# A four-layer graph network on one core: a third one-hot buffer and 22 picked columns in the first pass, product waits in the edge net, gathers without a wait on VectorE's picks

**Trace summary.** The page is one execution under the profiler, slowest core; times in us unless marked ns, Lnnn a source line. Parts: engine busy times, 40 slices in busy tenths (PEclk is TensorE's granted clock), DMA queues, the critical chain, the costliest instruction groups (busy, mean ns, idle before and its releaser), DMA issues.

```text
span 31883.3 us, 352386 instructions
## 1 busy us (share of the span) xinstructions
PE 21495.3 (67%) x127422; PEld 13386.5 (42%) x127422; DVE 15519.5 (49%) x36526; ACT 3582.6 (11%) x8593; POOL 15722.4 (49%) x16226
## 2 busy tenths in 40 slices
PE   4556647777757777756777667777577776777775
PEld 3344434444434444434444422223355555333332
DVE  4445545566545555544665543334344444333333
ACT  4455530000000000000000000000000000000000
POOL 4544444444444444444555555555445555455555
PEclk7677767777767777867888778888677777788887
DMA  3233322222212222212333312222233332111221
GB/s 112 79 89 93 94 70 68 67 67 67 67 44 68 67 66 67 67 44 89 113 115 112 98 50 74 74 74 76 59 94 97 98 97 82 53 55 55 56 56 46
DMA packets 1305716, 2406.10 MB, mean 75 GB/s; under 512 B 382697, under 2 KB 723386, under 8 KB 1295546
## 3 DMA queue, kind: packets, MB, share of 16 engines
q1 hardware_dynamic: 782948, 2196.52, 20.6%
q0 software_dynamic: 519104, 185.62, 5.2%
q10 hardware_dynamic: 1942, 1.42, 0.0%
HBM read 1733.07 MB, written 649.10 MB: 75 GB/s over the span
## 4 chain that ended last, share of the span: by engine, by line
PE 47%; issue 22%; DVE 14%; another core or an unknown queue 11%; DVEq 4%; POOL 1%; DMA 0%; ACT 0%; ACTq 0%; SPq 0%; POOLq 0%
PE psB L783 38%; PE psB L853 5%; DVE Sb L1294 3%; DVE prod L1335 2%; DVE xT L1176 2%; DVE arena L1148 2%; DVEq L1181 1%; PE psA L813 1%; PE psA L841 1%; PE psB L919 1%; DVEq L1205 1%; DVE sub L1182 1%; DVEq L1334 1%; DVE prod L1338 0%
## 5 line engine op out<-in xcount | busy, mean ns | idle before, releaser
L783 PE MATMUL psB<-xp,arena 128*128 128x238 bf16 x56728 | 7992.7, 295 | 4392.7 <-issue 3970.9
L783 PEld LDWEIGHTS psB<-xp,arena 128*128 128x128 fp8e3 x56728 | 5878.8, 107 | 6631.6 <-issue 5618.9
L783 PE MATMUL psB<-ext,arena 128*128 128x308 bf16 (+1 forms) x19712 | 3895.7, 350 | 1434.9 <-issue 1356.5
L555 POOL DMA_INDIRECT gb<-tab1b,srci x2232 | 2232.5, 1000 | 2413.3 <-DVE xT L1176 1082.1
L555 POOL DMA_INDIRECT gb<-tab3b,typi x2356 | 2257.8, 958 | 2339.5 <-DVE xT L1176 1463.5
L555 POOL DMA_INDIRECT gb<-tab1a,srci x2232 | 2237.8, 1003 | 2323.3 <-DVE xT L1176 1059.0
L783 PEld LDWEIGHTS psB<-ext,arena 128*128 128x128 fp8e3 x19712 | 1997.4, 102 | 3274.1 <-issue 1920.6
L555 POOL DMA_INDIRECT gb<-tab2b,srci x2356 | 2222.8, 943 | 1889.2 <-DVE xT L1176 1131.0
L555 POOL DMA_INDIRECT gb<-in_x,srci x1984 | 1883.8, 949 | 2374.1 <-DVE xT L1176 1700.7
L555 POOL DMA_INDIRECT gb<-tab3a,typi x1984 | 1967.4, 992 | 2137.6 <-DVE xT L1176 1309.5
L1335 DVE TENSOR_TENSOR prod<-psB,gb 128x1024 f32<-128x1024 f32 x1612 | 1974.7, 1225 | 2088.2 <-remote 1623.7
(11 more groups left out here) (337 smaller groups left out, 18790.5 us busy)
## 6 DMA issues: line engine op xcount, KB each, us to landing
arena<-oh_d SPq DMA_DIRECT2D x2110, 448.0 KB
hid<-oh_d SPq DMA_DIRECT2D x700, 448.0 KB
oh_d<-arena SPq DMA_DIRECT2D x620, 448.0 KB
ext<-oh_d SPq DMA_DIRECT2D x290, 448.0 KB
S2a<-Sb SPq DMA_DIRECT2D x62, 1404.0 KB
S2b<-Sb SPq DMA_DIRECT2D x62, 884.0 KB
ext<-in_attrT SPq DMA_DIRECT2D x404, 128.0 KB
S3a<-Sb SPq DMA_DIRECT2D x62, 832.0 KB
```

The costliest lines, as they stand in the source:

```text
L555: pool.indirect_dma_start(gb[:, o:o + width], None, table, at(idx[:, t:t + 1])).then_inc(l_gat[k][c % 2], 16)
L783: m = pe.matmul(psB[b][:, o:o + pk.width], pk.onehot(n)[:, g, u * P:(u + 1) * P], pk.part(g).bitcast(BF16), start=g == 0, stop=g == PG - 1)
```

**Timings so far.**

| what | value |
|---|---|
| median of three runs | 31,894.76 us (31,887.02 to 31,906.33) |
| profiled execution, its own time | 31,884.78 us |
| span of the profile | 31,883.3 us |
| mean granted TensorE clock | 0.775 of full speed |
| TensorE matmuls busy | 21,495.3 us (67%) |
| VectorE busy | 15,519.5 us (49%) |
| GpSimd busy | 15,722.4 us (49%) |
| ScalarE busy | 3,582.6 us (11%) |
| chain that ended last | PE 47%, "issue" 22%, DVE 14%, another core or an unknown queue 11% |

**Computes.**

```python
# 1: weighted sum
out = segment_sum(x[src] * edge_weight[:, None] * weight, dst)
x = layernorm(x + clip(x + out + x * self_loop_weight, 0, 1))
# 2: edge network and GRU, two repeats
W = (relu(edge_attr @ w1 + b1) @ w2 + b2).reshape(-1, 16, 16)
for _ in range(2):
    m = einsum('ei,eio->eo', hx[src], W)
    hx = gru(segment_sum(m, dst) / max(degree, 1), hx)
# 3: two attention layers (3 heads, then 1), selu after each
p = exp(leaky_relu(alpha_s[src] + alpha_d[dst]) - max_per_dst)
h = segment_sum(h[src] * p / sum_per_dst(p), dst)
# 4: two relational layers, 8 edge types
for r in range(8):
    out += segment_sum(x[src] * (type == r), dst) / count_r @ W[r]
```

**Patch.** The first pass gets a third one-hot buffer (`spare`), so that coding pair `n` waits on the pick and the store of pair `n - 3`. The number of picked columns `KM` goes from 20 to 22, in the first pass and in the sixth (k = 5, the one that gathers from `tab3a`), and VectorE makes six of the 14 one-hot parts. In the edge net (k = 1, 2) the products rotate over three buffers, and drains are replaced by waits on semaphores. The wait of the gathers on VectorE's kept picks is dropped. Some scratch moves to other tiles.

```diff
-KM = 20
+KM = 22
-OFF = (20, 16, 16, 20, 14, 20, 14)
+OFF = (22, 16, 16, 20, 14, 22, 14)
-NEAR = 5
+NEAR = 6
-LEAD = 4
...
-    return sum(m % KP >= KP - KEPT for m in range(n % 2, n, 2))
+    return sum(m % KP >= KP - KEPT for m in range(n % 3, n, 3))
...
-        PICK = (Pick(0, 16, xp, 24 * PJ, low, all3, groups=one, units=17),
+        PICK = (Pick(0, 16, xp, 24 * PJ, low + spare, all3, groups=one, units=17),
...  gathers
                     for i in range(TC - OFF[k]):
-                        kept = i * OFF[k] // (TC - OFF[k]) - LEAD
-                        if c >= 2 and i % 5 == 0 and kept > 0:
-                            pool.wait_ge(d_keep, PICK[k].call0 + c * OFF[k] + kept)
...  code, on VectorE and on ScalarE
-                if n >= 2:
-                    v.wait_ge(t_pick, 2 * (n - 1))
-                    v.wait_ge(l_kept[n % 2], 16 * kept_before(n))
+                if n >= 3:
+                    v.wait_ge(t_pick, 2 * (n - 2))
+                    v.wait_ge(l_kept[n % 3], 16 * kept_before(n))
...  net_pass
-                pr = [prod[:, i * 1024:(i + 1) * 1024].rearrange("p (t o i) -> p t o i", t=4, o=16) for i in range(2)]
+                groups = TC // 4
+                pr = [t.rearrange("p (t o i) -> p t o i", t=4, o=16) for t in (prod[:, 0:1024], prod[:, 1024:2048], arena[:, 2816:3840])]
...
                         v.wait_ge(t_weight, NG * rep + g + 1)
-                        v.drain()
-                        m = v.tensor_tensor(pr[i % 2], psB[g % 2][:, :].rearrange("p (t o i) -> p t o i", t=4, o=16),
+                        if i >= 3:
+                            v.wait_ge(d_message, (NCH * rep + c) * (groups - 1) + i - 2)
+                        m = v.tensor_tensor(pr[i % 3], psB[g % 2][:, :].rearrange("p (t o i) -> p t o i", t=4, o=16),
                                             bc(gv[:, 4 * i:4 * i + 4, :], 2, 16), ALU.mult).then_inc(d_product, 1)
                         if i:
-                            v.tensor_reduce(msg[:, 4 * i - 4:4 * i, :], pr[(i - 1) % 2], AX.X, ALU.add)
-                    v.drain()
-                    v.tensor_reduce(msg[:, TC - 4:TC, :], pr[(TC // 4 - 1) % 2], AX.X, ALU.add).then_inc(d_gbfree, 1)
+                            v.wait_ge(d_product, NG * rep + g)
+                            v.tensor_reduce(msg[:, 4 * i - 4:4 * i, :], pr[(i - 1) % 3], AX.X, ALU.add).then_inc(d_message, 1)
+                    v.wait_ge(d_product, NG * rep + (c + 1) * groups)
+                    v.tensor_reduce(msg[:, TC - 4:TC, :], pr[(groups - 1) % 3], AX.X, ALU.add).then_inc(d_gbfree, 1)
```

More of the change, by code:

```diff
@@ L267, in gnn_program @@
         l_key = [sem(f"l_key{i}") for i in range(2)]
-        l_kept = [sem(f"l_kept{i}") for i in range(2)]
+        l_kept = [sem(f"l_kept{i}") for i in range(3)]
         l_oh = [sem(f"l_oh{i}") for i in range(3)]
@@ L280, in gnn_program @@
             sem(f"d_{n}") for n in ("first", "zero", "key16", "find", "count", "cum", "ends"))
-        d_code, d_keep, d_row, d_typed, d_gbfree, d_sum, d_product, d_xe, d_zz = (
-            sem(f"d_{n}") for n in ("code", "keep", "row", "typed", "gbfree", "sum", "product", "xe", "zz"))
+        d_code, d_keep, d_row, d_typed, d_gbfree, d_sum, d_product, d_message, d_xe, d_zz = (
+            sem(f"d_{n}") for n in ("code", "keep", "row", "typed", "gbfree", "sum", "product", "message", "xe", "zz"))
         d_fix, d_fixexp, d_fixrow, d_input, d_evac, d_mid, d_act, d_block, d_stage, d_nodes = (
@@ L306, in gnn_program @@
         key_i = Sb[:, 0:KT].bitcast(I32)
-        k16 = Sb[:, 4 * KT:4 * KT + KT // 2].bitcast(F16)
+        k16 = prod[:, 0:KT // 2].bitcast(F16)
         W0 = 256
@@ L389, in keep_onehots @@
                 if i >= KP - KEPT:
-                    sp.dma_start(oh_d[c % 2][c // 2 * KEPT + i - KP + KEPT], pk.flat(n)).then_inc(l_kept[n % 2], 16)
+                    sp.dma_start(oh_d[c % 2][c // 2 * KEPT + i - KP + KEPT], pk.flat(n)).then_inc(l_kept[n % 3], 16)
                 if n + 2 < pk.last:
@@ L439, in stream @@
                 elif k == 1:
-                    for i in range(2):
-                        sp.wait_ge(l_kept[i], 16 * kept_before(NCH * KP + i))
+                    for n in range(NCH * KP, NCH * KP + 3):
+                        sp.wait_ge(l_kept[n % 3], 16 * kept_before(n))
                 if k:
@@ L654, in code @@
                     a.wait_ge(l_key[n % 2], 16 * (n // 2 + 1))
-                    if n >= 2:
-                        a.wait_ge(t_pick, 2 * (n - 1))
-                        a.wait_ge(l_kept[n % 2], 16 * kept_before(n))
+                    if n >= 3:
+                        a.wait_ge(t_pick, 2 * (n - 2))
+                        a.wait_ge(l_kept[n % 3], 16 * kept_before(n))
                     for g in range(NEAR, PG):
@@ L709, in scalar_program @@
             for k in range(7):
+                if k == 1:
+                    a.wait_ge(l_kept[2], 16 * sum(m % KP >= KP - KEPT for m in range(2, NCH * KP, 3)))
                 if k in (1, 2):
@@ L1099, in pick_keys @@
             def pick_keys():
-                q, b, r = (Sb[:, (i + 1) * KT:(i + 2) * KT] for i in range(3))
+                q, b, r = Sb[:, KT:2 * KT], Sb[:, 2 * KT:3 * KT], prod[:, KT // 2:KT // 2 + KT]
                 v.wait_ge(l_key16, 16)
@@ L1151, in spot_masks @@
             def spot_masks(pk):
-                tile, o = (pk.extra, 1200) if pk.k in (5, 6) else (XT, 0) if pk.k in (3, 4) else (sub, 400)
+                tile, o = (pk.extra, 1200) if pk.k in (5, 6) else (XT, 0) if pk.k in (3, 4) else (sub, 440)
                 return v3(tile[:, o:o + pk.off * 2 * PJ], 2 * PJ)
@@ L1329, in net_pass @@
                     v.drain()
-                    for i in range(TC // 4):
-                        g = c * TC // 4 + i
+                    for i in range(groups):
+                        g = c * groups + i
                         done = picks(k, done, pk.until(c, 0.9 * i * 4 / TC), 16)
                         v.wait_ge(t_weight, NG * rep + g + 1)
-                        v.drain()
-                        m = v.tensor_tensor(pr[i % 2], psB[g % 2][:, :].rearrange("p (t o i) -> p t o i", t=4, o=16),
+                        if i >= 3:
+                            v.wait_ge(d_message, (NCH * rep + c) * (groups - 1) + i - 2)
+                        m = v.tensor_tensor(pr[i % 3], psB[g % 2][:, :].rearrange("p (t o i) -> p t o i", t=4, o=16),
                                             bc(gv[:, 4 * i:4 * i + 4, :], 2, 16), ALU.mult).then_inc(d_product, 1)
                         if i:
-                            v.tensor_reduce(msg[:, 4 * i - 4:4 * i, :], pr[(i - 1) % 2], AX.X, ALU.add)
-                    v.drain()
-                    v.tensor_reduce(msg[:, TC - 4:TC, :], pr[(TC // 4 - 1) % 2], AX.X, ALU.add).then_inc(d_gbfree, 1)
+                            v.wait_ge(d_product, NG * rep + g)
+                            v.tensor_reduce(msg[:, 4 * i - 4:4 * i, :], pr[(i - 1) % 3], AX.X, ALU.add).then_inc(d_message, 1)
+                    v.wait_ge(d_product, NG * rep + (c + 1) * groups)
+                    v.tensor_reduce(msg[:, TC - 4:TC, :], pr[(groups - 1) % 3], AX.X, ALU.add).then_inc(d_gbfree, 1)
                     done = sums(k, c, 16, done, range(16), lambda q: msg[:, :, q], lambda q: same[:, span(c)])
```

**After the run.**

| | before | after |
|---|---|---|
| median | 31,882.72 us (eight runs, 31,844.83 to 31,906.33) | 36,620.67 us (eight runs, 36,605.85 to 36,645.61) |
| span of the profile | 31,883.3 us | 36,574.9 us |
| mean granted TensorE clock in the profile | 0.775 | 0.737 |

The account below looks back on a forecast made before the run. It took TensorE's picks, held up by GpSimd's gathers, as the bound. Longer starving adds 62 x (10 + 10 + 16) = 2,230 us, savings take 400: 31,895 + 2,230 - 400, about 33,700 us, range 32,300 to 34,900.

Parts of the forecast that it names:

- That bursts starve TensorE: Fifth pass: TensorE stays fed some 14 us of a gather burst, then starves; 38 gathers in a row starve it some 36 us.
- The rival that the prediction named for a faster outcome: Starvation costs per gather, not per burst; free gathers lose nothing, first pass takes 3,410 us: 30,850 us; chance of faster 0.15.
- 10 us a chunk in the fourth and fifth pass: Dropping the gathers' wait lengthens TensorE's starving, adding 10 us per chunk in each of these passes, over 62 chunks.
- 4 us a chunk in the second, third, sixth and seventh pass: Dropped wait adds only 4 us per chunk in each, for fewer gathers or slack elsewhere; 16 us together, times 62.
- 300 us off in the first pass: Three buffers let coding run one pair further ahead; 300 us saved, after eleven pairs and longer starving eat most.
- 100 us off in the edge net, for its drains: Edge net: removing its drains saves 100 us.

**Why the direction was right and the size too small.**

**The main cause.** The dropped wait is the whole loss. The change dropped the wait that holds GpSimd's gathers back until VectorE has kept enough of TensorE's picks (the rows that TensorE selects by one-hot matmuls). With it put back alone into the changed kernel the time was 31,565 us, 0.9992 of the kernel before, which takes 31,600 us on the chip of these runs; with it taken away alone from the kernel before, 36,324 us, 1.149 times, in one run. The wait broke the gathers of a chunk into bursts with pauses. Without it GpSimd issues 30 to 38 gathers one behind the other, and TensorE, whose picks set the pace, is fed for the start of such a burst and then starves until it is over. In the fifth pass it did 96 matmuls in a fed stretch of 20 us and 7 in a starved one. Counted as stretches of 4 us with six matmuls or fewer, it starved for 39% to 46% of the time of each pass, where it was 17% to 35%. Its idle time ahead of picks that nothing named ends grew from 7,183 to 11,261 us, 4,078 of the 4,738 us. How a burst of gathers stops TensorE stays open.

**That bursts starve TensorE: right.** This was read from one chunk of the trace before. Holding the gathers closer to the picks (the wait with a lead of 0 columns where it was 4), with no gather fewer, brought the time from 31,600 to 28,943 us: the length of bursts costs, not the gathers as such. The rival that the prediction named for a faster outcome, that each gather costs the same wherever it lies, is refuted by that.

**10 us a chunk in the fourth and fifth pass: nearly right.** They lost 12.6 and 11.3 us. For the fourth the prediction showed no reading, and that its 10 us came near is partly luck. For the fifth the prediction had 24 us of starving growing to 36; the counts give 23 (35% of 64.7) and 35 (46% of 76.0).

**4 us a chunk in the second, third, sixth and seventh pass: the step that failed.** They lost 9.6, 9.0, 11.8 and 10.9 us, 41 in sum where 16 was put. The prediction cut its estimate there for "fewer gathers or slack elsewhere" without a reading of how much these passes starved. Fewer gathers do not tell these passes from the other two: the seventh has 38 a chunk as the fifth has, and the fourth, which was given 10 us, has only 32. The sixth starved only 17% of 61.2 us, 10.6 us a chunk, with its gathers in bursts of at most 17, and so had the most to lose of these four: after, 40% of 73.0, 29 us. Nor does slack show: in a starved stretch of the sixth pass VectorE was busy for 2.7 of 32.6 us and in one of the seventh for 0.6 of 34.1.

**300 us off in the first pass: wrong in sign.** The prediction credited the first pass with 300 us for its third one-hot buffer, against a longer starved stretch that it did not size. The pass lost 9.3 us a chunk, 570 us from first to last store, and coding a pair of columns took 7.3 us of ScalarE's busy and idle time instead of 7.0. The first pass gathers too (30 columns a chunk), and its TensorE starved 39% of the time instead of 20%. With the wait taken away alone the pass took 4,915 us where it took 4,283 before. Starving is not all of it: TensorE's picks waited 354 us more there for nothing named and 258 us more for VectorE's one-hot parts, between the first and the last store. Nor did the third buffer, the two more columns and the sixth part on VectorE pay together with the wait put back: the first pass took 4,371 us from first to last store against 4,283 before, though that profile is from a chip on which the kernel before is 0.9% faster. This pass and the four above make 62 x (41 - 16) + 300 + 570 = 2,420 us of the 2,920 us by which the prediction was short; the fourth and fifth add 62 x 3.9 = 240 us, and the rest was not taken apart.

**100 us off in the edge net, for its drains: of that size at most, and not shown.** With the wait put back the two edge-net passes took 8,679 us from first to last store against 8,823 before; of these 144 us 79 (0.9%) can be the chip, and each figure is from one profile. What the other parts are worth one by one was not measured; in sum it is nothing.

**What to carry to other kernels.**

When an engine shows long idle time put down to nothing, lay its instruction count in short stretches beside GpSimd's indirect DMAs: the queue that is quiet in the averages may be the one that stops it. A wait that seems to hold an engine back for no reason may be pacing it; before it is dropped, look at a stretch of the same trace where it does not act, as the first two chunks of every pass here, and apply what is seen there to every pass. Here spreading the gathers more gave 8.3%, and bunching them cost 14.9%, with the same bytes.

**What the runs showed of the hardware.**

After a burst of gathers begins, TensorE runs at full rate for a count of instructions rather than for a time or a number of gathers. These are stretches after the change, from the start of a burst to the first lone matmul, in the fifth, the sixth and the seventh pass (busy us and instructions of TensorE's matmuls, its weight loads, VectorE, ScalarE and GpSimd; then its granted clock, the DMA share and GB/s):

```profile
22412.50:22428.80 16.30, 15.35 (x73) 6.96 (x71) 8.91 (x28) 0.00 (x0) 12.34 (x14) 1.00 0.27 70
...
27330.30:27337.50 7.20, 6.77 (x64) 6.07 (x61) 5.54 (x19) 0.61 (x2) 5.63 (x6) 1.00 0.47 155
...
33041.70:33057.30 15.60, 14.94 (x78) 7.62 (x76) 7.19 (x18) 0.75 (x2) 11.93 (x13) 1.00 0.23 66
```

73, 64 and 78 matmuls with nearly as many weight loads, in 16.3, 7.2 and 15.6 us and over 14, 6 and 13 gathers. Over 59 bursts of the sixth pass the count goes from 59 to 78 matmuls (the middle 80%) and the time from 7 to 21 us. After that one matmul comes at a time, until some 5 to 9 us past the start of the last gather. The granted clock was 0.50 in the starved stretch (the lower level, 1.2 GHz) and 1.00 (2.4 GHz) in the fed ones; it fell after TensorE had gone idle, and one level down does not make 7 of 96. The gathered rows have 16 words in the second pass and 36 in the fifth, and from the first lone matmul to the last gather starved TensorE does 0.50 and 0.46 matmuls a us in them (medians of 59 bursts), so the bytes of a row hardly show.

That the fetching of instructions from memory is what runs dry would be an obvious guess, and the trace speaks against it. The larger instruction queue (q8) carries 1,060 packets of 16.4 KB, one for every 248 matmuls and weight loads, so it is TensorE's, and a packet missing in a starved stretch says little: so few instructions are used there that none is due. In 364 of 416 starved stretches after the change no such packet landed between the first lone matmul and 2 us after TensorE was back at full rate (eight matmuls in 3 us). In 36 of them one landed at least 5 us before TensorE was back, 27 us before in the median. Here, in the second pass, a q8 packet starts at 9,360 us (the queues are those from 9,356 to 9,389 us), and in the 27 us from 9,362 us on TensorE still does only 12 matmuls:

```profile
q0 software_dynamic: 800, 0.21, 6.2%
q1 hardware_dynamic: 144, 0.46, 4.3%
q8 instruction: 1, 0.02, 0.3%
9362.00:9389.00 27.00, 4.29 (x12) 1.15 (x11) 2.72 (x3) 0.69 (x1) 17.96 (x19) 0.50 0.11 23
```

A one-hot load (q1) runs there as well, so a burst does not silence the other queues. What holds TensorE's instructions back during a burst, and where, stays open; no run tested it. The Trainium skill, on the page "Runtime: NRT & Kernel Launch" in its section "Instruction fetch mechanics", says that each engine's instructions stream in by blocks of 16 KiB through a DMA queue of its own, that TensorE holds 2,048 of them, and that the cost of crossing into the next block is "mostly hidden". The size of the block agrees with the 16.4 KB of this case's packets, and nothing in the trace contradicts the last point. That it holds 2,048 instructions no run here shows; it falters 125 to 154 matmuls and loads into the three bursts above.
